# Experts' weights written out as BF16 during the attention; last two row transposes of a unit between its up and down products, with another order of banks

### Which function is being tuned?

```python
# x: [8, 2048, 1024]; one batch element per core
xn = layernorm(x)
x  = x + attn(xn) + ffn(xn)

def attn(x):                       # 16 heads of 64
    q, k, v = split_heads(holo(x, "q")), ..., ...   # holo: (x @ basis.T) @ (amp*cos(phase)).T
    a = softmax(q @ k.T * 64**-0.5) @ v             # HARMONICS = 32, so rank 32
    return holo(merge(a), "o")

def ffn(x):                        # E = 8 experts, top 2, F = 1408, 2 shared experts
    scores = softmax(x @ gate_w.T)
    w, i = top_k(scores, 2); w = w / w.sum() * 2.5
    combine = zeros(T, E).at[rows, i].set(w)
    g = silu(einsum('td,edf->etf', x, w_gate)) * einsum('td,edf->etf', x, w_up)
    y = einsum('te,etd->td', combine, einsum('etf,efd->etd', g, w_down))
    return y + (silu(x @ sw_gate) * (x @ sw_up)) @ sw_down
```

### Which lines change?

- Before the routed part, 24 DMAs (CAST_STEP, tied to attention steps) read each expert's three FP32 weights from HBM and write them to HBM as BF16 (`half`). The units load from there, the overflow units by row index into the same tensors.
- `kept`, its clearing, `keep` and their waits are gone; so are the index table idxO and its three or so DVE operations.
- The load of Dw moves to step 72, and unit 0's gathers to steps 191, 194, ...
- `turned_at` in place of `turn_at`: the last two transposed tiles of the next unit come after the last up product and ahead of the down products; the wait for their copies moves from the first down tile to the third.
- `down_bank`: the order of the bank pairs over the down tiles changes.

```diff
+DW_STEP = 72
+CAST_STEP = tuple(6 + 9 * j for j in range(7)) + tuple(92 + 9 * j for j in range(17))
...
-def turn_at(u):
-        return ()
-    return tuple(range(4, 4 + 2 * tiles_of(u + 1), 2)) if u < E else (3, 5, 7, 9)
+def turned_at(u, k):
+        return []
+    n = tiles_of(u + 1)
+    if u >= E:
+        places = (3, 6, 10, 10)
+    elif n == MAIN_T:
+        places = (5, 7, 9, 11, 13, 16, 21, 21)
+    else:
+        places = (7, 12, 21, 21)
+    return [t for t in range(n) if places[t] == k]
...
-        return ((p_dn, g1, g2, g0, p_dn, g1, g2, p_dn) if u < E else (p_dn, g2, g0, g1))[place]
+        return ((g1, g2, p_dn, g0, g1, p_dn, g2, p_dn) if u < E else (g2, g0, p_dn, g1))[place]
...
-            for n, h in enumerate(kept):
-                for q in range(OV):
-
-                    e.wait_ge(pe_done, M["pe", "sc", 8 * (n * OV + q)])
-                    e.dma_start(h[q * 128:(q + 1) * 128, :].rearrange("p (c j) -> p c j", j=352),
-                                bass.AP(zeros, 0, [[352, 128], [0, NC8 * FE // 352], [1, 352]])
-                                ).then_inc(kept_clear, 16)
...
+            def write_half(j):
+                e_, m = j // 3, j % 3
+                if m < 2:
+                    w = (w_gate_h, w_up_h)[m][e_].rearrange("(p c) f -> p (c f)", c=NC8)
+                    to = half[m][e_ * 128:(e_ + 1) * 128, :]
+                else:
+                    w = w_down_h[e_].rearrange("(c p) d -> p c d", p=128)
+                    to = half[2][e_ * 128:(e_ + 1) * 128, :].rearrange("p (c d) -> p c d", c=NFM)
+                g.dma_start(to, w).then_inc(half_in[e_], 16)
...
+            loads = [(step_of[freed_by(k)], 0, k) for k in range(3, 2 * NGRP)]
+            loads += [(s, 1, j) for j, s in enumerate(CAST_STEP)] + [(DW_STEP, 2, 0)]
+            loads += [(191 + 3 * t, 3, t) for t in range(tiles_of(0))]
+            for s, kind, k in sorted(loads):
+                if kind == 0:
+                    g.wait_ge(pe_done, M["pe", "item", freed_by(k)])
+                    load_group(k)
+                elif kind == 1:
+                    g.wait_ge(pe_done, M["pe", "sc", s])
+                    write_half(k)
...
                 if u < E:
-                    for w, h in ((wG, w_gate_h), (wU, w_up_h)):
-                        g.dma_start(w[b][:, :], h[u].rearrange("(p c) f -> p (c f)", c=NC8)
+                    g.wait_ge(half_in[u], 48)
+                    for w, h in ((wG, half[0]), (wU, half[1])):
+                        g.dma_start(w[b][:, :], h[u * 128:(u + 1) * 128, :]
                                     ).then_inc(wgu_in[b], 16)
...
                     if u:
                         g.wait_ge(pe_done, M["pe", "gu", u - 1])
-                        if u < E + 1:
-                            g.wait_ge(gu_kept[(u - 1) % 2], 32 * ((u - 1) // 2 + 1))
-                    if u == E - 1:
-
-                        keep(u)
-                        g.wait_ge(gu_kept[0], 32 * E // 2)
-                        g.wait_ge(gu_kept[1], 32 * E // 2)
                     load_gu(u + 1)
                 if u + 2 < NUNIT:
                     gathers(u + 2)
-                if u < E - 1:
-                    keep(u)
...
-                    if k in turn_at(u):
-                        transposes(u + 1, turn_at(u).index(k))
+                    for tt in turned_at(u, k):
+                        transposes(u + 1, tt)
...
                         t.wait_ge(vec_done, M["vec", "h", u, len(units) - 1])
+                    if q == 2:
                         if u + 1 < NUNIT:
                             t.wait_ge(act_done, M["act", "xT",
                                                   tile0(u + 1) + tiles_of(u + 1) - 1])
```

More of the change, by code:

```diff
@@ L182, in build_once @@
     xn_h = nc.dram_tensor("xn", [T, D], BF16, kind="Internal")
-    kept = [nc.dram_tensor(f"kept_{n}", [OV * 128, NC8 * FE], BF16, kind="Internal") for n in "gud"]
+    half = [nc.dram_tensor(f"half_{n}", [E * 128, NC8 * FE], BF16, kind="Internal") for n in "gud"]
     base = (nc.sbuf_base + 31) // 32 * 32
@@ L200, in build_once @@
     lg_all = at("lg_all", [128, 128], F32, K0 + 4960)
-    zeros = at("zeros", [128, 352], BF16, K0 + 7072)
     idxG = at("idxG", [128, NTILE], I32, K0 + 5472)
@@ L204, in build_once @@
     idxWG = at("idxWG", [128, OV], I32, K0 + 6432)
-    idxO = at("idxO", [128, E], I32, K0 + 6464)
     nblk = at("nblk", [128, NUNIT], I32, K0 + 6656)
@@ L414, in build_once @@
         wd_in = sem("wd_in")
-        gu_kept = [sem(f"gu_kept{b}") for b in range(2)]
-        d_kept = sem("d_kept")
-        kept_clear = sem("kept_clear")
+        half_in = [sem(f"half_in{e}") for e in range(E)]
         xg_in = [sem(f"xg_in{b}") for b in range(XN)]
@@ L445, in sync @@
                 e.dma_start(xo[i][:, :], x_h[i * 128:(i + 1) * 128, :]).then_inc(xo_in[i], 16)
-            e.wait_ge(vec_done, M["vec", "const"])
-            for n, h in enumerate(kept):
-                for q in range(OV):
-                    e.wait_ge(pe_done, M["pe", "sc", 8 * (n * OV + q)])
-                    e.dma_start(h[q * 128:(q + 1) * 128, :].rearrange("p (c j) -> p c j", j=352),
-                                bass.AP(zeros, 0, [[352, 128], [0, NC8 * FE // 352], [1, 352]])
-                                ).then_inc(kept_clear, 16)
             for i in range(NT):
@@ L470, in gpsimd @@
             g.reg_mov(last_row, T - 1)
-            last_kept = g.alloc_register("last_kept")
-            g.reg_mov(last_kept, OV * 128 - 1)
+            last_half = g.alloc_register("last_half")
+            g.reg_mov(last_half, E * 128 - 1)
             C.up("iota2d")
@@ L545, in gpsimd, with gather @@
                        allow_small_or_imprecise_dtypes=True).then_inc(pool_done, 1)
[L547 to L553, removed]
+            def gather(u, t):
+                a = tile0(u) + t
+                if a >= XN:
+                    g.wait_ge(pe_done, M["pe", "xT", a - XN])
+                g.indirect_dma_start(
+                    xg[:, (a % XN) * D:(a % XN + 1) * D], None, xn_h[:, :],
+                    bass.IndirectOffsetOnAxis(ap=idxG[:, a:a + 1].bitcast(U32), axis=0),
+                    bounds_check=last_row, oob_is_err=False).then_inc(xg_in[a % XN], 16)
@@ new lines, in gathers, with clear_rows @@
+            def gathers(u):
+                for t in range(tiles_of(u)):
+                    gather(u, t)
+            def clear_rows():
+                g.wait_ge(pe_done, M["pe", "sc", 191])
+                C.up("xg_clear")
+                g.memset(xg[:, :], 0.0).then_inc(pool_done, 1)
+                g.wait_ge(pool_done, M["pool", "xg_clear"])
+                for b in range(4):
+                    g.wait_ge(xn_sent[b], 16 * NT // 4)
+            def write_half(j):
[7 more added lines that the diff above has]
+                g.dma_start(to, w).then_inc(half_in[e_], 16)
@@ new lines, in gpsimd, with freed_by @@
+            step_of = {it: s for s, it in flat}
+            def freed_by(k):
+                half_, c = (k - 3) // NGRP, ((k - 3) % NGRP) * 2 + 1
+                return ("U", c, 2 * half_ + 1)
+            loads = [(step_of[freed_by(k)], 0, k) for k in range(3, 2 * NGRP)]
[8 more added lines that the diff above has]
+                    write_half(k)
+                elif kind == 3:
+                    if k == 0:
+                        clear_rows()
+                    g.wait_ge(pe_done, M["pe", "sc", s])
+                    gather(0, k)
+                else:
@@ L565, in load_gu @@
                 if u < E:
-                    for w, h in ((wG, w_gate_h), (wU, w_up_h)):
-                        g.dma_start(w[b][:, :], h[u].rearrange("(p c) f -> p (c f)", c=NC8)
+                    g.wait_ge(half_in[u], 48)
+                    for w, h in ((wG, half[0]), (wU, half[1])):
+                        g.dma_start(w[b][:, :], h[u * 128:(u + 1) * 128, :]
                                     ).then_inc(wgu_in[b], 16)
                 else:
-                    for w, h in ((wG, kept[0]), (wU, kept[1])):
+                    for w, h in ((wG, half[0]), (wU, half[1])):
                         g.indirect_dma_start(
@@ L574, in load_gu @@
                                                       axis=0),
-                            bounds_check=last_kept, oob_is_err=False).then_inc(wgu_in[b], 16)
+                            bounds_check=last_half, oob_is_err=False).then_inc(wgu_in[b], 16)
             def load_d(u):
                 if u < E:
-                    g.dma_start(wD[:, :].rearrange("p (c d) -> p c d", c=NFM),
-                                w_down_h[u].rearrange("(c p) d -> p c d", p=128)
-                                ).then_inc(wd_in, 16)
+                    g.dma_start(wD[:, :], half[2][u * 128:(u + 1) * 128, :]).then_inc(wd_in, 16)
@@ L582, in load_d @@
                 else:
                     g.indirect_dma_start(
-                        wD[:, :], None, kept[2][:, :],
+                        wD[:, :], None, half[2][:, :],
```

(15 more changed lines are left out.)

### Where does the old version spend its time?

The page is one execution under the profiler, slowest core; times in us unless marked ns, Lnnn a source line. Parts: engine busy times, 40 slices in busy tenths (PEclk is TensorE's granted clock), DMA queues, the critical chain, the costliest instruction groups (busy, mean ns, idle before and its releaser), DMA issues.

```text
span 1550.1 us, 31813 instructions; the slowest of 8 cores (1497.6 to 1550.1 us)
## 1 busy us (share of the span) xinstructions
PE 1389.4 (90%) x11909; PEld 748.1 (48%) x12001; DVE 588.8 (38%) x1018; ACT 863.1 (56%) x796; POOL 373.7 (24%) x337
## 2 busy tenths in 40 slices
PE   3479999999999999998999999999999899999753
PEld 3333333333333333332333676776767585967453
DVE  5645776543223233333322133222323232323254
ACT  4656777778777778776774243333424252523254
POOL 6650000010000000004000224243333333341554
PEclk9769999999999999999999999999999999999855
DMA  9577877899920245323093499999999999994400
GB/s 200 162 144 143 177 149 158 163 165 177 209 84 1 70 76 73 45 39 55 11 174 101 104 170 157 173 149 174 152 185 140 182 142 174 158 149 71 58 2 2
DMA packets 152659, 190.64 MB, mean 123 GB/s; under 512 B 27701, under 2 KB 121909, under 8 KB 150464
## 3 DMA queue, kind: packets, MB, share of 16 engines
q0 software_dynamic: 85632, 123.61, 51.3%
q1 hardware_dynamic: 66880, 65.02, 15.5%
HBM read 270.04 MB, written 158.33 MB: 276 GB/s over the span
## 4 chain that ended last, share of the span: by engine, by line
PE 76%; DVE 7%; issue 5%; DMA 4%; ACT 4%; SPq 2%; POOL 1%; another core or an unknown queue 1%; DVEq 0%; POOLq 0%; ACTq 0%
PE p_f L1689 18%; PE p_sc L1849 15%; PE p_f L1747 10%; PE p_f L1878 6%; PE p_sc L1764 5%; PE p_pv L1778 5%; PE p_sm L1849 3%; PE p_pv L1849 3%; DMA out<-y,idxG 3%; PE p_sm L1782 3%; PE p_f L1800 2%; ACT Pt L1470 2%; PE p_pv L1878 2%; PE p_sm L1878 2%; DVE hT L1396 1%
## 5 line engine op out<-in xcount | busy, mean ns | idle before, releaser
L1470 ACT ACTIVATE Pt<-p_sc,bias 128x2048 bf16<-128x2048 f32 x256 | 504.1, 1969 | 172.8 <-PE p_sc L1764 167.2
L1689 PE MATMUL p_f<-xnT,gring 128*128 128x512 bf16 x1408 | 338.7, 384 | 7.0 <-DVE A L1272 4.1
L1689 PEld LDWEIGHTS p_f<-xnT,gring 128*128 128x128 bf16 x1408 | 124.6, 98 | 175.6 <-issue 52.3
L659 POOL DMA_INDIRECT out<-y,idxG x80 | 125.3, 1567 | 221.8 <-ACT y L1509 150.8
L1396 DVE TENSOR_TENSOR hT<-sg,p_sc 128x512 bf16<-128x512 bf16 x152 | 104.5, 688 | 191.9 <-PE p_sc L1849 135.0
L1747 PE MATMUL p_f<-Dw,hS 128*128 128x512 bf16 x704 | 166.2, 380 | 0.0
L1849 PE MATMUL p_sc<-xT,wG 128*128 128x0 bf16 x1216 | 138.6, 251 | 19.5 <-issue 11.3
L485 POOL DMA_DIRECT2D gring<-sw_gate x22 | 19.5, 886 | 562.5 <-PE p_f L1689 386.3
L1498 ACT ACTIVATE sg<-p_sc 128x512 bf16<-128x512 f32 x152 | 90.0, 597 | 105.8 <-PE p_sc L1849 59.9
L1878 PE MATMUL p_f<-wD,hT 128*128 128x0 bf16 x616 | 112.9, 335 | 38.9 <-DVE hT L1396 30.4
L1849 PE MATMUL p_sc<-xT,wU 128*128 128x0 bf16 x1216 | 139.0, 251 | 6.6 <-issue 6.6
(11 more groups left out here) (277 smaller groups left out, 1574.2 us busy)
## 6 DMA issues: line engine op xcount, KB each, us to landing
wG<-w_gate POOLq DMA_DIRECT2D x8, 2816.0 KB
wU<-w_up POOLq DMA_DIRECT2D x8, 2816.0 KB
wD<-w_down POOLq DMA_DIRECT2D x8, 2816.0 KB
gring<-sw_gate POOLq DMA_DIRECT2D x22, 512.0 KB, 8.7
gring<-sw_up POOLq DMA_DIRECT2D x22, 512.0 KB, 10.7
kept_g<-zeros SPq DMA_DIRECT2D x4, 2816.0 KB, 13.1
kept_u<-zeros SPq DMA_DIRECT2D x4, 2816.0 KB, 14.9
kept_d<-zeros SPq DMA_DIRECT2D x4, 2816.0 KB, 36.0
```

The costliest lines, as they stand in the source:

```text
L659: g.indirect_dma_start(out_h[:, :], bass.IndirectOffsetOnAxis(ap=idxG[:, n:n + 1].bitcast(U32), axis=0), y[a % YN][:, :], None, bounds_che ...
L1470: s.activation(Pt[st % 2][:, :], p_sc[:, :], AF.Exp, scale=0.125, bias=bias[:, st // 64:st // 64 + 1]).then_inc(act_done, 1)
L1689: mm = t.matmul(p_f[m][:, :], gring[k % 3][:, w0:w0 + 128], xnT[:, kc * T + tg * 512: kc * T + tg * 512 + 512], start=(kc == 0), stop=(kc ...
```

### What were the times without the change?

| what | value |
|---|---|
| time, median of 3 runs | 1551.85 us (1547.96 to 1690.84) |
| the profiled execution | 1551.82 us, span 1550.1 us (core 3, the slowest) |
| spans, cores 0 to 3 / 4 to 7 (median) | 1538.4 us / 1505.0 us |
| mean granted TensorE clock of core 3 | 0.944 |
| PE busy / ACT / DVE / POOL | 90% / 56% / 38% / 24% |
| chain that ended last | PE 76%, DVE 7%, issue 5%, DMA 4%, ACT 4% |
| software queue q0 (issued by GpSimd) | 123.61 MB, 51.3% of 16 engines' span |
| hardware queue q1 (issued by SyncE) | 65.02 MB, 15.5% |

### What was expected?

The prediction took TensorE, despite full DMA engines, to bound the routed part. Its sum was 1551.9 - 18 (hole before the down products) - 5 (y) = 1529 us, range 1503 to 1553.

### Did it help?

Change in run time: +7.2%.

The changed kernel takes 1661.72 us (median of 4 runs, 1655.85 to 1671.06) against 1553.12 us of the kernel before on the same chips: a ratio of 1.0717, 95% interval 1.0641 to 1.0792. It is slower by some 109 us. The ratio is that of fast runs alone, without a slow one of 1690.84 us of the kernel before.

What follows compares the result with a forecast made beforehand.

Steps and rivals of the forecast that it cites:

- The queue is nearly full but holds: Attention: 24 writes share GpSimd's queue with the ring loads, some 25 us each against about 29; adds 0 to 3 us.
- 25 us for a write-out: Attention: two pieces of the same size took 49.4 us to land, some 25 us each.
- the ring loads: Attention: the ring load of 8.7 us may come 25 us later, but is asked for some 50 us ahead.
- The rival for the other side: Attention: HBM-to-HBM writes much over 25 us, ring holds TensorE; 10 us for half gives about 1640; slower by over 2%: 0.10.
- That TensorE bounds the routed part, so that halving its loads buys little: Routed part: no TensorE wait for a weight listed, so halving weight reads and dropping `keep` buys little by itself.
- 18 for hT: Routed part: TensorE's largest wait, 27.0 us for hT ahead of the down products; 18 us of it counted back.
- 5 for y: Routed part, fifth down tile: 8.1 us wait for y, from output adds landing late; 5 us counted back.
- the waits of issue: Routed part: the 17.9 us of issue waits stay.
- Two transposes in the hole before the down products, 18 us: Routed part: two transposed tiles of 0.91 us each fill 1.8 us of the hole in each of 11 units; 18 us.

### Why was the prediction wrong?

The forecast was 1529 us with a range of 1503 to 1553; measured were 1661.72 us against 1553.12. The changed kernel is slower because its 24 write-outs of the experts' weights ask for more DMA time than the attention has, and everything else that the attention loads or stores comes late: unit 0 begins at 1028.8 us instead of 872.5 (means of 8 cores). With every second write-out left out it begins at 876.0, and with all 24 as plain BF16 copies at 888.4; with the write-outs but the old order of transposes and banks the kernel takes 1678.98 us.

**"The queue is nearly full but holds": this step failed.** I put about 25 us for a write-out beside the 29 us between two of them, and stopped there. The sum with the attention's own load was not made. A piece of the size of `w_gate` is 128 packets of 22,528 B; in the changed kernel one takes 3,147 ns in the mean (core 3, 130 to 960 us), and 128 x 3.147 / 16 engines is 25 us; the pieces of `w_down` cost about as much (with the shared expert's Dw, 241 us for ten pieces of 1,408 packets of 2,048 B). What was left out is the attention's own load. Between two write-outs it takes 10 us of the engines (0.37 of the 27 us that nine steps take at (880 - 107) / 256 us a step; the prediction's 830 us gave 29). So 35 us are asked for in every 27. Over the whole attention: the packets of the kernel before add up to 446 us of all 16 engines from 100 to 880 us on core 3, of which the cleared `kept` tensors, now gone, were 142 (49,152 packets of 704 B at 46.4 ns). That leaves 303 us, and with 24 x 25 = 600 us it makes 903 us, in an attention of 773. The excess is 130 us. The packets of 512 B, most of them the ring's, took 77.7 ns in place of 64.8 as well, which is 34 us more; together 164, and the start of unit 0 moved by 156. The same sum gives 24 x 14.4 + 303 = 649 us with BF16 copies, and 12 x 20 + 303 = 543 us with half of the write-outs (one costs 18 to 24 us there, by core). Both are under 773, and unit 0 began 16 us late in the first and 3.5 in the second. Over 773 they are shares of 0.84 and 0.70; the 8 cores show 0.84 and 0.71 there, and 1.00 with all write-outs.

**That 25 us fitted was luck.** It was read from the landing of two loads from HBM into SBUF, a time that includes their wait behind other transfers. Of the engines these loads took 19 us each in the kernel before (1,408 packets of 2,048 B at 220 ns), and the loads of experts' weights into SBUF 17 us (128 packets at 2,118 ns). With 17 or 19 us the sum gives 711 or 759 us, both under 773, and would have said that all is well. The share that the attention already used stood in the trace of before (0.86 from 120 to 400 us, 0.37 from 500 to 800); what a write to HBM costs the engines did not, and had to be put higher than a load's.

**Only the ring loads were looked at.** The prediction let them come 25 us later and found 50 us of slack. They came 34 us later in the median (42.5 us to landing on the slowest core, where 8.7 had been read on the slowest core of the kernel before) and cost 45.2 us of waits on core 3. The dearer one was not in it at all: the output tile xo, with two buffers and a store and a load in series, cost 96.5 us (42.3, 39.1 and 15.1, the last through the value sums that stand behind it on DVE). Its stores went from 2.7 to 19.6 us though they use another queue, so counting what shares GpSimd's queue was the wrong list.

**The rival for the other side was the right one, and its price was partly luck.** It had the queue backing up and the ring holding TensorE, at about 1640 us, given a chance of 0.10. It asked for a write-out that takes "much longer than 25 us". To landing it did, 60 to 72 us; but of the engines it took 25, and that was enough. The rest of the 60 to 72 is mostly the wait in a queue with a backlog. It also had unit 0 waiting for its weights, and no such wait is listed: the last long stalls were for the output tile. Its 10 us for each of 12 writes, 120 us, stand for the 156 measured.

**That TensorE bounds the routed part, so that halving its loads buys little: half true.** The routed part became 31.8 us shorter (650.5 to 618.7, means of 8 cores), where I had counted 23: 18 for hT (what a unit's down products read) and 5 for y (the scaled output tile), with the waits of issue, which show no releaser, staying. Waits for hT fell by 18.0 us (30.2 to 12.2), those for y by 5.6 (13.5 to 7.9), those of issue by 2.5 (10.7 to 8.2), and TensorE was busy for 5.9 us less. So these terms came out near their size. But no wait for a weight showed, and yet the BF16 loads without `keep` are worth 19 us there with the old order kept (650.5 to 631.7 us), and I had given them 5 at most. The waits for y are a transfer's wait at one remove.

**Two transposes in the hole before the down products, 18 us: right mechanism, and not additive.** With this part of the change alone on the kernel before, the hT waits of the routed part fell from 30.2 to 12.5 us, and the time stayed (ratio 0.9987, 0.9949 to 1.0025), as waits for y and issue rose from 24.2 to 40.8. With the loads eased it gave 17 us (1678.98 to 1661.72). The wait for y behind the hole was the next bound, and I had not asked what it would become once the hole was closed; why the waits of issue rose as well is not known.

**What the runs leave open.** Why issue waits differ so between cores (from 1.9 to 41.2 us in the routed part with the new order alone, and from 0.4 to 38.7 with half of the write-outs, where DMA is not full) no run here tells; that full DMA engines cause them is at most part of it. Nor was it tried whether the same write-outs with the output tiles moved earlier, or a third xo buffer, would lose less; by the sum above they would not, as long as all 24 stand ahead of unit 0's weights in the queue. Whether the write-outs of the late experts could run in the routed part instead, where the DMA share is 0.66 after the change, was not tried either.

### What carries over to other kernels?

Before transfers move into a stage with idle DMA engines, add up the stage: engine time of what comes, plus the share that the stage already uses, against its length; an interval just above one transfer's time can be too short if the stage has loads of its own. Price a transfer by its bytes at both ends when both ends are in HBM, with all cores at it at once. Price it by the engines' time and not by the time to landing. And when a hole on the critical path is closed, look at what waits just behind it: here a gain of 0 became one of 17 us only once the transfers behind the next wait were eased.

### What did the runs show of the hardware?

The costs of packets, from the traces' own records of duration, core 3, GB/s over 16 engines and from the mean:

| packet | stretch | mean ns | shortest ns | written GB/s | HBM read + written GB/s |
|---|---|---|---|---|---|
| FP32 in HBM to BF16 in SBUF, 22,528 B written | before, 950 to 1350 us | 2118 | 1678 | 170 | 340 |
| BF16 in HBM to SBUF, 22,528 B | after, 1050 to 1450 us | 1038 | 834 | 347 | 347 |
| FP32 in HBM to BF16 in HBM, 22,528 B written | after, 130 to 960 us | 3147 | 1678 | 115 | 344 |
| BF16 in HBM to HBM, 45,056 B | BF16 copies, 500 to 850 us | 3605 | 1665 | 200 | 400 |

The shortest packets go by the bytes read alone: 45,056 B read take 1665 to 1678 ns, with the conversion and without, into SBUF and into HBM, and 22,528 B read take 834 (430 and 432 GB/s). So neither the conversion nor the way to HBM costs anything by itself. The means are longer. In the first and third rows, where the DMA engines were full, they come to nearly the same HBM traffic, read and written together; that would account for the write-out to HBM being 1.5 times as dear as the same load to SBUF (3147 to 2118 ns), but no run tested it by itself. (The second row's 347 is a mean of packets near 834 ns and longer ones, in a stretch where the engines were not full.) With half of the write-outs a quarter of core 3's packets of this form take 1,679 ns or less (429 GB/s read); the same packet on the same engines takes 1.9 times as long when every core writes out all the time. So "DMA 9" in a slice need not mean that the engines move bytes at their best rate. No run here held a neighbouring core still, so that the engines wait on memory that the cores share, and not on something of the core's own, is a reading of these rates and not shown.

The Trainium skill, HBM Reference, Specifications (TRN2), says that the two cores of a pair share their HBM, with about 358 GB/s for each when both stream and about 425 for one alone, bounded by its 16 DMA engines. The traces agree: 340 and 344 GB/s in the two rows where the DMA engines were full, and 429 for the fastest quarter. The copies' 400 lies above the shared figure, and it is a mean of one core in a stretch where the DMA share was 0.88 and not 1.
